# Attention and feed-forward on one core: GpSimd's bias rows behind the divisions, row statistics in two halves, and the normalising work reordered

### What does this kernel compute?

```python
def _xattn(q_in, k_in, v_in, key_mask, Wq, bq, Wk, bk, Wv, bv, Wo, bo):
    qw = (q_in @ Wq + bq).reshape(B, M, HEADS, QSIZE)
    kw = (k_in @ Wk + bk).reshape(B, N, HEADS, QSIZE)
    vw = (v_in @ Wv + bv).reshape(B, N, HEADS, KSIZE)
    a = jnp.einsum('bmhd,bnhd->bhmn', qw, kw) / jnp.sqrt(jnp.float32(QSIZE))
    a = jnp.where(key_mask[:, None, None, :], a, -jnp.inf)
    a = jax.nn.softmax(a, axis=-1)
    o = jnp.einsum('bhmn,bnhd->bmhd', a, vw).reshape(B, M, HEADS * KSIZE)
    return o @ Wo + bo

def _ffn(x, W_r, W_k, W_v, mu_r, mu_k):
    x_prev = jnp.concatenate([jnp.zeros((B, 1, C), x.dtype), x[:, :-1, :]], axis=1)
    xr = mu_r * x + (1.0 - mu_r) * x_prev
    xk = mu_k * x + (1.0 - mu_k) * x_prev
    r = jax.nn.sigmoid(xr @ W_r.T)
    return r * (jnp.square(jax.nn.relu(xk @ W_k.T)) @ W_v.T)

x = x + _xattn(_layernorm(x), ctx, ctx, mask, Wq, bq, Wk, bk, Wv, bv, Wo, bo)
x = x + _ffn(_layernorm(x), W_r, W_k, W_v, mu_r, mu_k)
```

### What was edited?

The arithmetic is the same; the programs of three engines are reordered, and GpSimd gets two new waits. ScalarE: the seed of the layer norm's inverse root goes ahead of the first softmax seed, and the four row blocks are normalised in one go, ahead of the second o_hi. GpSimd: add_bo moves from ahead of e_lo to behind both, and waits for the middle operation of the first division (norm_step 4m + 2); the two o_lo wait for the middle operation of the second division (norm_step 4m + 4). VectorE: half of the row statistics is taken one step earlier, behind the first q_lo, and rstd_newton moves ahead of the first division. The statistics of the feed-forward block's first tile move one step later; the last two steps of part 2 are written out on ScalarE and GpSimd in another order. The conditions on outputs_at(m) change the place of x_hi and x_lo in steps 0 and 1 alone, since outputs_at(m) is empty only there; in all other steps x_lo was already ahead of the residuals.

```diff
@@ -778,41 +778,43 @@
                         exponentials(a)
                         exponentials(a + 1)
                     q_hi(e)
+                    if norm_at(m) is not None:
+                        rsqrt_seed(act, norm_at(m))
                     if m >= 0:
                         sum_inverse_seed(a)
-                    if norm_at(m) is not None:
-                        rsqrt_seed(act, norm_at(m))
                     q_hi(e + 1)
                     if m >= 0:
                         sum_inverse_seed(a + 1)
                     if m >= -1:
                         max_hi(m + 1)
+                    if not outputs_at(m):
+                        for n in chunks:
+                            x_hi(T, n)
                     if m >= 0:
                         o_hi(a)
-                    for n in chunks:
-                        x_hi(T, n)
+                    if outputs_at(m):
+                        for n in chunks:
+                            x_hi(T, n)
                     if norm_at(m) is not None:
-                        for j in range(2):
+                        for j in range(TT):
                             normalise(act, norm_at(m), j)
                     if m >= 0:
                         o_hi(a + 1)
-                    if norm_at(m) is not None:
-                        for j in range(2, TT):
-                            normalise(act, norm_at(m), j)
 
                 a = UNITS - 4
                 exponentials(a)
                 exponentials(a + 1)
                 weight_hi(0)
                 weight_hi(1)
+                ffn_normalise(0, 0, 0)
                 sum_inverse_seed(a)
+                for j in range(1, TT):
+                    ffn_normalise(0, 0, j)
                 max_hi(STEPS - 1)
                 sum_inverse_seed(a + 1)
+                exponentials(a + 2)
+                weight_hi(2)
                 o_hi(a)
-                weight_hi(2)
-                exponentials(a + 2)
-                for j in range(TT):
-                    ffn_normalise(0, 0, j)
                 o_hi(a + 1)
                 weight_hi(3)
                 exponentials(a + 3)
@@ -849,16 +851,29 @@
                     nc.gpsimd.memset(m[:, :, 0, DH:P].bitcast(F32), value)
                     nc.gpsimd.memset(m[:, :, 1, 0:DH].bitcast(F32), value).then_inc(v_set, 1)
 
-                for m in range(STEPS):
+                for m in range(STEPS - 2):
+                    e_lo(2 * m)
+                    e_lo(2 * m + 1)
+                    if m == STEPS - SPT:
+                        rsqrt_seed_ffn(0)
+                    pool.wait_ge(norm_step, 4 * m + 2)
                     for i in outputs_at(m):
                         if output_of(i)[1] == 0:
                             add_bo(output_of(i)[0], output_of(i)[2])
-                    e_lo(2 * m)
-                    e_lo(2 * m + 1)
-                    if m == STEPS - SPT - 1:
-                        rsqrt_seed_ffn(0)
+                    pool.wait_ge(norm_step, 4 * m + 4)
                     o_lo(2 * m)
                     o_lo(2 * m + 1)
+                a = UNITS - 4
+                e_lo(a)
+                e_lo(a + 1)
+                for j in range(TT):
+                    add_bo(TILES - 1, j)
+                e_lo(a + 2)
+                o_lo(a)
+                o_lo(a + 1)
+                e_lo(a + 3)
+                o_lo(a + 2)
+                o_lo(a + 3)
                 rest()
 
             @block.vector
@@ -917,26 +932,33 @@
                 for m in range(-2, STEPS - 2):
                     a, c, e = 2 * m, 2 * m + 2, 2 * m + 4
                     T, chunks = x_chunks(m)
+                    outputs = outputs_at(m)
                     if m >= -1:
                         maxima(c)
                         maxima(c + 1)
                     if norm_at(m) is not None:
-                        statistics(dve, norm_at(m))
-                    if m == STEPS - SPT - 1:
+                        statistics(dve, norm_at(m), 1)
+                    if m == STEPS - SPT:
                         ffn_statistics(0, 0)
                     q_lo(e)
+                    if norm_at(m + 1) is not None:
+                        statistics(dve, norm_at(m + 1), 0)
+                    if norm_at(m) is not None:
+                        rstd_newton(dve, norm_at(m))
                     if m >= 0:
                         divide(a)
-                    if norm_at(m) is not None:
-                        rstd_newton(dve, norm_at(m))
-                    if m == STEPS - SPT - 1:
-                        ffn_newton(0)
                     q_lo(e + 1)
+                    if not outputs:
+                        for n in chunks:
+                            x_lo(T, n)
                     if m >= 0:
                         divide(a + 1)
-                    for n in chunks:
-                        x_lo(T, n)
-                    for i in outputs_at(m):
+                    if m == STEPS - SPT:
+                        ffn_newton(0)
+                    if outputs:
+                        for n in chunks:
+                            x_lo(T, n)
+                    for i in outputs:
                         residual(i, pb[:, i % 2, :])
 
                 y = outputs_at(STEPS - 2) + outputs_at(STEPS - 1)
```

### What did one profiled run look like?

The page is one execution under the profiler, slowest core; times in us unless marked ns, Lnnn a source line. Parts: engine busy times, 40 slices in busy tenths (PEclk is TensorE's granted clock), DMA queues, the critical chain, the costliest instruction groups (busy, mean ns, idle before and its releaser), DMA issues. The chain is left out here.

```text
span 1880.6 us, 24286 instructions
## 1 busy us (share of the span) xinstructions
PE 1783.7 (95%) x9232; PEld 1437.3 (76%) x9232; DVE 1385.0 (74%) x2067; ACT 1082.9 (58%) x1611; POOL 784.1 (42%) x608
## 2 busy tenths in 40 slices
PE   7779999999999999999999999997999999999999
PEld 6557777777777777777777777775788888888887
DVE  6557777777777777776877777866878868868855
ACT  5366666666665666666666656565544544544542
POOL 4134445445445354444453545443233333333322
PEclk9889999999999999999999999999999999999999
DMA  9500201311202032012031010221021221221101
GB/s 327 186 23 1 68 23 45 90 46 45 68 1 68 23 90 68 23 46 68 1 101 46 34 68 23 91 68 68 28 85 45 66 69 45 66 69 45 68 23 45
DMA packets 84228, 115.82 MB, mean 62 GB/s; under 512 B 24080, under 2 KB 32656, under 8 KB 84112
## 3 DMA queue, kind: packets, MB, share of 16 engines
q1 hardware_dynamic: 78464, 105.87, 17.4%
q10 hardware_dynamic: 5648, 8.39, 1.2%
HBM read 72.30 MB, written 41.94 MB: 61 GB/s over the span
## 5 line engine op out<-in xcount | busy, mean ns | idle before, releaser
L840 POOL TENSOR_TENSOR o_l<-o,o_h 128x512 fp32r<-128x512 f32 x128 | 164.7, 1287 | 534.9 <-ACT o_h L768 534.9
L836 POOL TENSOR_TENSOR e_l<-e,e_h 128x512 fp32r<-128x512 f32 x256 | 323.4, 1299 | 128.3 <-ACT e_h L753 128.3
L49 PE MATMUL pa<-x_h,wq_h 128*128 128x512 f32 x512 | 209.3, 409 | 10.0 <-DVE nmax L889 7.5
L49 PE MATMUL pb<-wo_h,o_h 128*128 128x512 f32 x504 | 205.5, 408 | 0.2 <-DVE nmax L889 0.2
L50 PE MATMUL pa<-x_l,wq_h 128*128 128x512 f32 x512 | 202.3, 395 | 0.0
L51 PE MATMUL pa<-x_h,wq_l 128*128 128x512 f32 x512 | 201.7, 394 | 0.0
L50 PE MATMUL pb<-wo_l,o_h 128*128 128x512 f32 x504 | 199.5, 396 | 0.0
L51 PE MATMUL pb<-wo_h,o_l 128*128 128x512 f32 x504 | 199.1, 395 | 0.0
L883 DVE SCALAR_TENSOR_TENSOR q_l<-pa,bq_col,q_h 128x512 fp32r<-128x512 f32 x128 | 96.0, 750 | 137.6 <-ACT q_h L738 135.6
L753 ACT ACTIVATE e<-pu,mask_bias 128x1024 f32<-128x1024 f32 x128 | 142.5, 1114 | 89.5 <-PE pu L587 89.4
L896 DVE TENSOR_TENSOR res<-pu,o 64x512 f32<-64x512 f32 x128 | 89.0, 695 | 119.9 <-ACT o L764 117.8
(11 more groups left out here) (195 smaller groups left out, 4686.8 us busy)
## 6 DMA issues: line engine op xcount, KB each, us to landing
rows<-in_x_dram SPq DMA_DIRECT2D x16, 1024.0 KB, 5.4
xr<-in_x_dram SPq DMA_DIRECT2D x64, 256.0 KB, 2.8
x_scratch<-xr SPq DMA_DIRECT2D x64, 256.0 KB, 2.1
out_dram<-res SPq DMA_DIRECT2D x15, 1024.0 KB, 5.1
x<-x_scratch SPq DMA_DIRECT2D x12, 1024.0 KB, 8.1
rows<-x_scratch SPq DMA_DIRECT2D x4, 1024.0 KB, 7.9
wraw<-in_L_xattn_Wk_dram SPq DMA_DIRECT2D x2, 1024.0 KB, 9.4
wraw<-in_L_xattn_Wv_dram SPq DMA_DIRECT2D x2, 1024.0 KB, 8.4
```

What stands on the lines that cost most here:

```text
L49: nc.tensor.matmul(out, w_h, x_h, start=first, stop=False)
L836: nc.gpsimd.tensor_tensor(e_l[:, s % 2, h, :], e32[:, s % 2, h, :], e_h[:, s % 2, h, :], ALU.subtract).then_inc(el_done, 1)
L840: nc.gpsimd.tensor_tensor(o_l[:, s % PAIRS, :], o32[:, s % PAIRS, :], o_h[:, s % PAIRS, :], ALU.subtract).then_inc(ol_done, 1)
```

### How fast was the old version?

| | before |
|---|---|
| median of 3 runs | 1882.11 us (1881.31 to 1884.36) |
| profiled execution | 1882.42 us |
| its span | 1880.6 us |
| TensorE matmul busy | 1783.7 us (95%) |
| VectorE busy | 1385.0 us (74%) |
| ScalarE busy | 1082.9 us (58%) |
| GpSimd busy | 784.1 us (42%) |

### What did the forecast say?

TensorE was taken as the limit in the attention steps, with the idle time in front of it to be won. 1882 - 15 - 5 - 3 + 2 = 1861 us, between 1852 and 1876.

### Did it help?

Run time went down by 2.5%.

| | before | after |
|---|---|---|
| median | 1882.61 us (1881.31 to 1884.36, 4 runs) | 1835.84 us (1835.12 to 1836.91, 4 runs) |
| profiled execution | 1882.42 us | 1835.14 us |
| span | 1880.6 us | 1833.3 us |
| ratio to before | | 0.9751, 95% interval 0.9735 to 0.9768 |

The account below looks back on a forecast made before the run.

Parts of the forecast that it names:

- 15 us from o_l: Attention steps with transposed rows: holding o_l back brings x_l 0.58 us sooner in 26 waits, 15 us won.
- 5 us from the bias rows ahead of e_l: Layer-norm step on GpSimd: bias rows moved behind e_l cost nothing; some 5 of 9.7 us of e_l waits go.
- 3 us from the maxima: VectorE: halved statistics and the earlier Newton step bring the next maxima sooner; some 3 of 6.6 us of waits go.
- 2 us lost at the end: Written-out end: 2 us slower, as a residual there waits for bias rows now behind e_l.
- the Newton step would bring only the maxima sooner: VectorE: the Newton step ahead of the first division fills gaps; with halved statistics, some 3 us of maxima waits go.
- The rival named for a slower kernel: GpSimd's held-back work delays next e_l, 0.2 us in 64 steps; guard meets another wait: 1890 us; chance of slower 0.06.

### Why the prediction had the direction and the largest cause, and missed the size

Forecast were 1861 us, 21 us less than before, as 15 us from o_l, 5 us from the bias rows ahead of e_l, 3 us from the maxima, and 2 us lost at the end. Measured were 1835.8 us, 46.8 us less, below the lower bound of 1852 us. Built up part by part, the wait that holds o_l back gave 24.9 us (1882.15 to 1857.21 us), the layer norm's new order and the new end together another 16.0 us (to 1841.17 us), and the bias rows behind e_l the last 5.3 us (to 1835.84 us). What failed in the forecast is the sizes of three terms: o_l was put at 15 us and is worth 24.9, the layer norm's work at 3 us and is worth some 11, and the end was to lose 2 us and won 8.9.

In what follows a step runs from TensorE's first guard (a product whose maxima shift the softmax) to that of the next step. A tile is four steps: the layer-norm step, two steps that end in a wait for x_l (the low part of the transposed rows), and a third. e_l and o_l are the low parts of the exponentials and of the attention's output, which GpSimd subtracts. A division by the softmax sums is five VectorE operations, and each step has two divisions.

**The main cause is that GpSimd's o_l no longer runs into VectorE's second division.** Adding only the wait that holds o_l back, to the kernel before, gave 24.9 us (1882.15 to 1857.21 us); taking only it out of the kernel after cost 22.4 us. In the kernel before, 48 of the 128 middle operations of the divisions took over 0.8 us, median 0.69 us otherwise, because an o_l was under way; each ended some 0.55 us behind that o_l. With the wait, one is left, in the last steps, where the wait was not added. Another operation of the same division shows which ones suffer: the middle one, which reads two operands from SBUF, is stretched; the one ahead of it, which reads one of its two from PSUM, is not. In the kernel before, all 128 of the latter are alike, though 17 of them began while a GpSimd operation was under way (ns, least/median/most):

```profile
L897 DVE TENSOR_TENSOR res<-pu,o x128: 682/683/684, 103.7 to 1296.4; 64x512 f32<-64x512 f32 x128
...
L899 DVE SCALAR_TENSOR_TENSOR res<-res,o x128: 691/693/1458, 104.4 to 1297.1; 128x512 f32<-128x512 f32 x128
```

The Trainium skill has this rule in "SBUF — State Buffer", section "Who interferes with whom": a VectorE instruction with two SBUF inputs and a GpSimd instruction that reads SBUF contend for a shared port pair that works as a lock, and the order of issue decides which one is blocked. The two rows and both runs agree; in them GpSimd came first.

**The term for it, 15 us, was mis-sized.** It took 0.58 us times the 26 listed waits for x_l. For these it was right: with the wait alone they fell by 14.4 us (32.2 to 17.8 us), and the two x_l steps of a tile got 0.55 and 0.53 us shorter. But the same collision also sat in the step ahead of the layer norm's, where no x_l is waited for and nothing was counted. There it made the second o_l late, behind it on GpSimd the bias rows and the e_l of the layer-norm step, and for this e_l TensorE waits. The e_l started 4.99 us behind the step's first guard before and 4.39 us behind it with only o_l's wait added, and the layer-norm step got 0.54 us shorter. Three steps a tile at 0.54 us, 15 tiles, make 24 us.

**The terms for e_l and the maxima, 5 and 3 us, were read off the list of TensorE's waits, and the list is short.** Of the 9.7 us listed for e_l, 5.5 us were the single wait that was left standing, so the list itself had only 4.2 us for a term of 5. Of the 6.6 us listed for the maxima all but 0.5 us went. In a layer-norm step of the kernel before the list has 0.27 us for e_l. The matmul ahead of it:

```profile
610.30 0.40 PE L598 MATMUL pu<-e_h,vz_l 128*128 128x512 f32 x1
```

It is drawn until 610.70, but undisturbed matmuls of this shape start 0.23 us apart; the next one started at 610.96, so 0.43 us were lost, and 0.17 us of them lie under a modelled end. A wait of these matmuls that is listed at 0.2 to 0.5 us is thus told at half to three quarters of its size, and one under 0.17 us not at all. Lengths of steps have no such gap: the layer-norm step was 18.04 us before and 17.26 us after, the step behind it 20.20 and 18.78 us.

**That the Newton step would bring only the maxima sooner was the wrong step about VectorE.** The Newton step is five small VectorE operations that refine the layer norm's inverse root. Taking back just its place, and that of ScalarE's seed for it, cost 23.1 us, with the statistics and normalisations as well 27.1 us. Ahead of the first division it lies in time in which VectorE would wait for ScalarE's seed of the division; behind it, it pushes the second q_l (the low part of the queries), the second division and all behind them: TensorE waited for that division for 8.1 us in 16 waits, against 1.7 us in 2 after the whole change, and for the maxima for 7.1 us in 15, against 0.5 us in 1. About 1.0 us of that in every tile is a collision that the kernel before did not have: the moved bias rows meet the Newton step's first operation, 1.19 us instead of 0.17 us for 128x4 values. So the costs of undoing single parts add to 22.4 + 5.3 + 27.1 + 8.9 = 63.7 us, more than 46.8 us; without 15 such collisions of 1.0 us it is 49 us. What the layer norm's new order is worth with the bias rows in their old place was not run by itself, but two runs differ by it in the steady steps: the step behind the layer norm's was 19.65 us with only o_l's wait added and 18.91 us with all but the moved bias rows, 0.74 us a tile, 11 us. In one such step 0.37 us of it is at the maxima (the matmul behind them started 0.34 us behind the one ahead of it instead of 0.71 us) and 0.33 us at e_l, which the forecast did not count here. Whether the four normalisations in one go win or cost anything was not run by itself.

**The bias rows behind e_l, predicted at 5 us, gave 5.3 us**, by the kernel after with them back in front (1841.2 us). The size was right by luck: it was read off listed waits for e_l, which went with o_l's wait already (only the single one of 5.5 us was still listed then). In front, the rows made the layer-norm step 0.23 us longer, out of the 0.78 us that it lost in the kernel before, of which the collision had 0.54 us, and the step behind it 0.13 us, which the forecast had not.

**The end, predicted at 2 us lost, gave 8.9 us.** The fear was that a residual would wait for bias rows now behind e_l. It does, for 2.65 us, without harm worth the name; TensorE waited 1.18 us for the division behind it, where it had waited 0.80 us before:

```profile
1230.60 0.50 PE L587 MATMUL pu<-q_h,k_h 64*128 64x512 f32 x2 [1.18 <-DVE o L917]
```

What the forecast left standing was the single 5.5 us wait for e_l. The new order of GpSimd and ScalarE removes it whole, and its aftermath. TensorE of the kernel before behind the wait, then the stretches around it (us, busy time of PE, PEld, DVE, ACT, POOL, and the granted clock behind POOL), and one of the kernel after at the same place:

```profile
1282.38 0.80 PE L600 MATMUL pu<-e_l,v_h 128*128 128x512 f32 x1 [5.54 <-POOL e_l L836]
1282.98 0.63 PE L597 MATMUL pu<-e_h,v_h 128*128 128x512 f32 x1
1283.40 0.63 PE L598 MATMUL pu<-e_h,vz_l 128*128 128x512 f32 x1
```

```profile
1276.00:1290.00 14.00, 8.46 (x33) 6.44 (x32) 3.34 (x6) 6.71 (x11) 8.62 (x7) 0.76 0.21 72
...
1282.98:1286.00 3.02, 3.02 (x11) 2.32 (x10) 0.00 (x0) 1.40 (x3) 3.02 (x3) 0.50 0.04 8
1286.00:1290.00 4.00, 4.00 (x20) 3.32 (x19) 2.06 (x4) 1.50 (x3) 0.02 (x1) 0.97 0.00 0
```

```profile
1236.00:1250.00 14.00, 13.68 (x73) 10.85 (x70) 9.13 (x15) 8.76 (x14) 6.86 (x6) 1.00 0.33 99
```

Behind the wait matmuls start 0.42 us apart instead of 0.23 us, and the granted clock is 0.50 until 1286.00, the lower of its two levels (1.2 instead of 2.4 GHz); from there it is 0.97 on average. The mean of 0.76 over 14 us has the idle time in it. At the place in the kernel after it is 1.00. As an estimate from these rows, some 3.6 us of matmuls at half the clock cost 1.8 us, and with the wait of 5.5 us that is 7.3 of the 8.9 us; the shares were not measured apart. "TensorE: Matmul & The Clock Gate" of the Trainium skill (Part 1) says that an idle TensorE falls to 1.2 GHz, and the trace agrees: 0.50 behind an idle time of 5.54 us.

The rival named for a slower kernel, 1890 us, was that GpSimd's held-back work piles up onto e_l and that the guard meets another wait as soon as x_l is earlier. Neither happened: the third step of a tile is 17.26 us in both kernels, TensorE's list has no wait for e_l after, and with o_l's wait alone the x_l steps got 0.55 and 0.53 us shorter of the 0.58 us that the collision held the division. Its price did not follow from its terms either: 0.2 us in each of 64 steps is 12.8 us, which makes 1895 us from 1882 us and 1874 us from 1861 us.

### What carries over to other kernels?

Look in the trace for operations of one form with two durations, and for what the other engine does meanwhile: here one semaphore wait that starts GpSimd's subtraction some 1.4 us later against the division (from 0.6 us ahead of its middle operation's start to 0.8 us behind it) is worth 25 us of 1882. When such a wait or a move frees one place, check that the moved work doesn't land on another operation that it holds up, above all one that reads twice from SBUF, however small it is. And size stalls by start-to-start distances, of matmuls and of whole steps, not by the sum of the listed waits.

### What did the runs show of the hardware that was not expected?

- A VectorE operation on 128x4 values is held until GpSimd's operation is over, as a large one is. In the kernel after it still happens at a place where it costs little: the Newton step's second operation meets e_l and takes 1.22 us instead of 0.16 us, just ahead of the first division, which starts at 595.35, 0.31 us behind the seed that it waits for (594.41 to 595.04):

```profile
593.50 1.22 DVE L89 TENSOR_TENSOR small<-small 128x4 f32<-128x4 f32 x1
...
595.35 0.69 DVE L911 TENSOR_TENSOR res<-pu,o 64x512 f32<-64x512 f32 x1
...
594.41 0.63 ACT L764 ACTIVATE o<-o 128x512 f32<-128x512 f32 x1
```

- An operation with a single SBUF tensor as input can be held too. The one that adds the epsilon to the layer norm's variances runs under e_l in the kernel after and takes 0.59 us in 14 of 16 cases, against 0.17 us in the two in which GpSimd is quiet; the statistics ahead of it take 0.68 us with GpSimd busy or not:

```profile
591.63 0.59 DVE L75 TENSOR_SCALAR small<-small 128x4 f32<-128x4 f32 x1
```

- A held 128x512 operation that started 0.4 to 0.9 us into an o_l ends 0.55 us behind it, though alone it takes 0.69 us, so it is not begun anew behind the o_l. The 128x4 one ends 0.02 us behind the bias rows.
- A single idle stretch of 5.5 us in a kernel that otherwise keeps TensorE busy was followed by a granted clock of 0.50 for the next 3 us; putting the order back that makes it cost 8.9 us in all.
